# Scores of two key tiles from seven half-width block products in an attention-like tokenizer

## The diff under test

Keys of a pair of tiles are cut in two tile halves and two width halves (K11, K12, K21, K22), the 512 queries in two column halves and two width halves. The 2 x 2 block product (eight products of 128 x 128 keys with 256 query columns) is made as seven products of sums of blocks (the Winograd form of Strassen's scheme), 21 matmuls of 256 columns in place of 24 of the same size (12 of 512). Four of the seven key forms are sums: GpSimd makes them while the keys are projected; they are stored to DRAM and streamed back, 512 KB a pair of tiles and query chunk. One bank gathers a running sum over four products, and ScalarE copies it out after each of the first three; TensorE waits for each copy before it adds the next product. GpSimd subtracts two copies, VectorE makes the four score blocks, GpSimd multiplies three of them by the gate. The gate's ring goes from four buffers to two. Pairs of key tiles are taken from the 13th on, in a circle.

TensorE, per pair of key tiles:

```diff
-                    for i in range(ST):
-                        past(pe, mul_done, M * ST + i - 1)
...
-                            for w, x in split_products(kt_hi[:, k, rows], kt_lo[:, k, rows],
-                                                       x_hi[:, h, k, :], x_lo[:, h, k, :]):
-                                n += 1
-                                mm = pe.matmul(S[i % 2][:, :], w, x, start=n == 1, stop=n == 3 * KD)
-                        mm.then_inc(scores, 1)
...
-                        if i >= 2:
-                            retain(M, i - 2)
+                    for p in range(NG):
...
+                        if not early(n, 2):
+                            pe.wait_ge(raised, raise_count(n - 2, P22_OK))
+                        product(main[:, HALF:CH], 2, 5, start=True)
+                        product(main[:, 0:HALF], 0, 0, stop=False).then_inc(scored, 1)
+                        product(side[:, 0:HALF], 1, 1, start=True)
+                        weigh(0, 0)
+                        if not (early(c, 1) and p < 4):
+                            pe.wait_ge(ks_ld[p % 4], (M * 4 + p // 4 - b) * 16)
+                        pe.wait_ge(snapped, 3 * n + 1)
+                        product(main[:, 0:HALF], "1", 6, stop=False).then_inc(scored, 1)
+                        product(side[:, HALF:CH], "3", 2)
+                        weigh(0, 1)
+                        pe.wait_ge(snapped, 3 * n + 2)
+                        product(main[:, 0:HALF], "0", 3, stop=False).then_inc(scored, 1)
+                        weigh(1, 0)
+                        weigh(1, 1)
+                        pe.wait_ge(snapped, 3 * n + 3)
+                        product(main[:, 0:HALF], "2", 4).then_inc(scored, 1)
```

ScalarE:

```diff
+                        snap(FIRST_OK, slice(0, HALF))
+                        if p == 2 and not early(c, 1):
+                            keep_y(M - 1, 1)
...
+                        snap(SIX_OK, slice(2 * HALF, 3 * HALF))
+                        if not (early(c, 1) and p == 0):
+                            high_p(n, p)
+                        snap(FIVE_OK, slice(HALF, 2 * HALF))
+                        if p == 1 and not early(c, 1):
+                            keep_y(M - 1, 0)
...
+                def high_p(n, p):
+                    s = (p - 1) % 2
+                    for t in range(2):
+                        act.wait_ge(gated, 2 * n - 1 + t)
+                        if t == 1:
+                            act.wait_ge(raised, raise_count(n - 1, P22_OK))
+                        past(act, ret_done, 2 * n - 5 + t)
+                        nc.scalar.activation(p_hi[:, 2 * s + t, :], p32[:, s, t * CH:(t + 1) * CH], ACT.Copy).then_inc(hi_done, 1)
```

VectorE and GpSimd:

```diff
+            def raise_and_gate(n, p):
...
+                dve.wait_ge(scored, score(n - 1, FIVE_OK))
+                dve.wait_ge(fifth, n)
+                nc.vector.tensor_tensor(a_b, side[:, :], a_b, ALU.add).then_inc(raised, 1)
+                dve.wait_ge(scored, score(n - 1, SEVEN_OK))
+                nc.vector.tensor_tensor(c21, main[:, HALF:CH], c21, ALU.add).then_inc(raised, 1)
+                dve.wait_ge(raised, raise_count(n - 1, LOW_OK))
+                nc.vector.scalar_tensor_tensor(c21, main[:, 0:HALF], d, c21, ALU.add, ALU.subtract).then_inc(raised, 1)
+                dve.wait_ge(gate_ld[s], gate_loads(n - 1, p - 1))
+                nc.vector.scalar_tensor_tensor(p22, main[:, 0:HALF], d, gate[:, s, 1, HALF:CH],
+                                               ALU.add, ALU.mult).then_inc(raised, 1)
...
+            def times_gate(n, p):
...
+                pool.wait_ge(raised, raise_count(n - 1, ROW_OK))
+                nc.gpsimd.tensor_tensor(p32[:, s, 0:CH], p32[:, s, 0:CH], gate[:, s, 0, :], ALU.mult).then_inc(gated, 1)
+                pool.wait_ge(raised, raise_count(n - 1, C21_OK))
+                nc.gpsimd.tensor_tensor(p32[:, s, CH:CH + HALF], p32[:, s, CH:CH + HALF], gate[:, s, 1, 0:HALF],
+                                        ALU.mult).then_inc(gated, 1)
...
+                    for p in range(NG):
+                        n = M * NG + p
+                        if not (early(c, 1) and p == 0):
+                            times_gate(n, p)
+                        if not early(M, 1):
+                            if p == 6:
+                                rstds(M - 1)
+                            for at, what in ((8, times_gamma), (10, plus_beta), (12, plus_bias)):
+                                if p in (at, at + 1):
+                                    for j in (2 * (p - at), 2 * (p - at) + 1):
+                                        what(M - 1, j)
+                        pool.wait_ge(snapped, 3 * n + 3)
+                        nc.gpsimd.tensor_tensor(p32[:, p % 2, CH:CH + HALF], p32[:, p % 2, HALF:CH],
+                                                p32[:, p % 2, CH:CH + HALF], ALU.subtract).then_inc(fifth, 1)
```

GpSimd in the projection, beside the low parts of the values that it made before:

```diff
+                    nc.gpsimd.tensor_tensor(S1, K21, K22, ALU.add).then_inc(s_sum, 1)
+                    nc.gpsimd.tensor_tensor(S3, K11, K21, ALU.subtract).then_inc(s_sum, 1)
+                    pool.wait_ge(s_sum, J * 4 + 1)
+                    nc.gpsimd.tensor_tensor(S2, S1, K11, ALU.subtract).then_inc(s_sum, 1)
+                    pool.wait_ge(s_sum, J * 4 + 3)
+                    nc.gpsimd.tensor_tensor(S4, K12, S2, ALU.subtract).then_inc(s_sum, 1)
```

More of the change, by code:

```diff
@@ L9 @@
 GT = 2
-RG = 4
 RP = 4
+FORMS = 7
+FIRST = 12
 EPS = 1e-5
@@ L248, in tokenizer, with score, raise_count, group @@
         END = pr.B * NC
+        FIRST_OK, SIX_OK, FIVE_OK, SEVEN_OK = range(1, 5)
+        ROW_OK, LOW_OK, C21_OK, P22_OK = range(1, 5)
+        def score(n, which):
+            return n * 4 + which
+        def raise_count(n, which):
+            return n * 4 + which
+        def group(p):
+            return (p + FIRST) % NG
         def chunks(eng, b, step):
@@ L316, in project @@
                         sp.dma_start(W["wr"][:, :], ins["ffn_wr"].partition_broadcast(P)).then_inc(pr.sem("wr_ld"), 16)
+                    if not early(c, 1):
+                        store_forms(b, c - 1, J - 1, 1 - h)
                 chunks(sp, b, project)
-                def attend(c, M, h):
[L321 to L329, removed]
+                store_forms(b, NC - 1, (b + 1) * NC - 1, 1)
@@ new lines, in load_forms @@
+                def load_forms(n, p):
+                    sp.wait_ge(scored, score(n - 4, SEVEN_OK))
+                    sp.dma_start(ks[:, p % 4].rearrange("p i f k -> p (i f k)").bitcast(F32),
+                                 scratch["ks"][b, group(p) // 2, group(p) % 2]).then_inc(ks_ld[p % 4], 16)
+                def attend(c, M, h):
+                    for p in range(NG):
+                        n = M * NG + p
+                        if early(c, 1) and p == 2:
+                            sp.wait_ge(st_ks, (b + 1) * NC * 16)
+                        if p + 2 < NG:
+                            if not (early(c, 1) and p < 2):
+                                load_forms(n + 2, p + 2)
+                        elif not is_last(c):
+                            load_forms(n + 2, p + 2 - NG)
+                        if early(c, 1) and p < 2:
+                            sp.wait_ge(s_lo_ok, (b + 1) * NC - 1 + p)
+                        if not early(n, 2):
+                            sp.wait_ge(gated, 2 * n - 2)
+                            sp.wait_ge(raised, raise_count(n - 2, P22_OK))
+                            pr.stand_alone(sp)
+                        sp.dma_start(gate[:, p % 2, :, :], ins["gateT"][c, group(p)]).then_inc(gate_ld[p % 2], 16)
+                        if p == 1 and not (is_last(c) and b == pr.B - 1):
+                            sp.wait_ge(xf_lo, 4 * M + 4)
+                            pr.stand_alone(sp)
+                            past(sp, hw_kept, M - 1)
+                            pr.stand_alone(sp)
+                            if is_last(c):
+                                load_x(b + 1, 0, xp_ld[0])
+                            else:
+                                load_x(b, c + 1, xm_ld)
@@ L337, in load_mn @@
             def load_mn(c, h, last):
[L339 to L342, removed]
+                if early(c, 2):
+                    sp.wait_ge(scored, score((END - 1 + c) * NG - 1, SEVEN_OK))
                 if last:
@@ L358, in _, with keep_y @@
         def _(act):
[L359 to L368, removed]
+            def keep_y(Q, m):
+                if m == 0:
+                    past(act, y_turned, Q)
+                    past(act, st_mnT, Q * 32)
+                    act.wait_ge(ret_done, (Q + 1) * ST)
+                nc.scalar.activation(yT[:, m, :], Y[m][:, :], ACT.Identity,
+                                     bias=W["bo_col"][:, m:m + 1]).then_inc(y_evac, 1)
             def keep_mnT(Q):
@@ L373, in keep_mnT, with high_x, high_v @@
                 for m in range(KD):
-                    nc.scalar.activation(mT_hi[:, m, :], TR[2 + m][:, :], ACT.Copy).then_inc(mnT_hi_ok, 1)
```

(158 more changed lines are left out.)

282 lines of the change are left out of this document (155 added, 127 removed).

## The computation

```python
q = x @ Wq + bq
k = x @ Wk + bk
v = x @ Wv + bv
scores = jnp.einsum('btd,bsd->bts', q, k)
retained = jnp.einsum('bts,bsd->btd', d_gamma_batched * scores, v)
y = retained @ Wo + bo
out = jnp.where(y >= 0, y, prelu_a * y)
```

## Where the time went without the edit

| what | value |
|---|---|
| median of three runs | 2026.91 us (2026.64 to 2030.33) |
| span of the profiled execution | 2025.3 us |
| PE busy | 1961.4 us (97%) |
| DVE busy | 1221.4 us (60%) |
| ACT busy | 692.1 us (34%) |
| POOL busy | 455.3 us (22%) |
| DMA, mean | 124 GB/s, 250.12 MB in all |
| chain that ended last, PE line 676 (value product) | 35% of the span |
| chain that ended last, PE line 691 (scores) | 35% of the span |

### Profiler output for the unedited kernel

One profiled execution on the slowest core, in us unless ns is written; L12 is line 12 of the kernel. 1 busy time (PEld: TensorE's weight loads), 2 busy tenths in 40 slices (PEclk: granted clock), 3 DMA queues, 4 the chain that ended last, 5 costly groups with the idle time before them and its releaser, 6 DMA issues.

```text
span 2025.3 us, 27366 instructions
## 1 busy us (share of the span) xinstructions
PE 1961.4 (97%) x9440; PEld 1621.5 (80%) x9440; DVE 1221.4 (60%) x2246; ACT 692.1 (34%) x1121; POOL 455.3 (22%) x582
## 2 busy tenths in 40 slices
PE   8999999999999999999999999999999999939998
PEld 7888888888888888888888888888887878828897
DVE  5646565665656566766565656565565558867553
ACT  6322222222222225522222222222223547625553
POOL 5202020202202022420120202020120347623442
PEclk9999999999999999999999999999999999969999
DMA  5232433333243433233424333333424559721110
GB/s 158 92 104 91 148 107 124 115 124 130 87 166 100 139 114 126 84 104 125 154 70 162 119 121 114 124 104 125 145 78 157 197 207 313 271 68 55 43 42 32
DMA packets 87841, 250.12 MB, mean 124 GB/s; under 512 B 11696, under 2 KB 32176, under 8 KB 87728
## 3 DMA queue, kind: packets, MB, share of 16 engines
q1 hardware_dynamic: 83296, 240.26, 35.4%
q0 software_dynamic: 3072, 8.44, 1.3%
q10 hardware_dynamic: 1360, 0.01, 0.0%
HBM read 194.05 MB, written 54.62 MB: 123 GB/s over the span
## 4 chain that ended last, share of the span: by engine, by line
PE 91%; DVE 4%; issue 2%; ACT 2%; POOL 1%; DMA 0%; DVEq 0%; ACTq 0%; POOLq 0%
PE bank L676 35%; PE bank L691 35%; PE bank L1658 5%; PE bank L1679 4%; PE bank L834 4%; PE bank L1227 2%; PE bank L646 1%; PE bank L722 1%; PE bank L620 1%; PE bank L630 1%; PE bank L723 1%; PE bank L661 1%; DVE kt L490 1%; PE bank L881 1%; DVE vf L501 0%
## 5 line engine op out<-in xcount | busy, mean ns | idle before, releaser
L691 PE MATMUL bank<-x_hi,kt 128*128 128x512 f32 x2048 | 724.2, 396 | 1.5 <-DVE work L528 1.4
L528 DVE SCALAR_TENSOR_TENSOR work<-bank,d_col,gate 128x512 f32<-128x512 f32 x512 | 384.1, 751 | 553.1 <-PE bank L691 544.0
L405 ACT ACTIVATE p_hi<-work 128x512 fp32r<-128x512 f32 x512 | 324.1, 633 | 1065.3 <-PE bank L676 1020.4
L691 PEld LDWEIGHTS bank<-x_hi,kt 128*128 128x128 f32 x2048 | 384.8, 188 | 90.0 <-DVE work L528 2.5
L676 PE MATMUL bank<-p_hi,v_hi 128*128 128x512 f32 x1024 | 407.5, 398 | 0.3 <-ACT yT L367 0.2
L676 PE MATMUL bank<-p_hi,v_lo 128*128 128x512 f32 x1024 | 404.3, 395 | 0.0
L676 PE MATMUL bank<-p_lo,v_hi 128*128 128x512 f32 x1024 | 403.9, 394 | 0.0
L691 PE MATMUL bank<-x_lo,kt 128*128 128x512 f32 x1024 | 401.0, 392 | 0.0
L516 DVE TENSOR_TENSOR p_lo<-work,p_hi 128x512 fp32r<-128x512 f32 x512 | 367.9, 719 | 29.3 <-ACT p_hi L405 29.2
L579 POOL TENSOR_SCALAR spread<-mv 128x4 f32<-128x4 f32 x16 | 3.9, 242 | 1124.4 <-DVE mv L459 1124.4
L676 PEld LDWEIGHTS bank<-p_hi,v_hi 128*128 128x128 f32 x1024 | 192.2, 188 | 50.4 <-DVE p_lo L516 5.3
(11 more groups left out here) (241 smaller groups left out, 2314.2 us busy)
## 6 DMA issues: line engine op xcount, KB each, us to landing
gate<-in_gateT SPq DMA_DIRECT2D x256, 512.0 KB, 3.6
work<-in_xT SPq DMA_DIRECT2D x32, 512.0 KB, 4.9
scratch_rows<-rows SPq DMA_DIRECT2D x16, 518.0 KB, 3.8
scratch_h<-work SPq DMA_DIRECT2D x16, 512.0 KB, 3.0
scratch_mn<-mn_sb SPq DMA_DIRECT2D x16, 512.0 KB, 6.8
scratch_mT_hi<-mT_hi SPq DMA_DIRECT2D x16, 512.0 KB, 2.7
scratch_mT_lo<-mT_lo SPq DMA_DIRECT2D x16, 512.0 KB, 4.0
gate<-scratch_mn SPq DMA_DIRECT2D x16, 512.0 KB, 4.3
```

Of the source, the lines that this page charges most:

```text
L405: nc.scalar.activation(p_hi[:, i % 2, :], p32[:, i % RP, :], ACT.Copy).then_inc(hi_done, 1)
L528: nc.vector.scalar_tensor_tensor(p32[:, i % RP, :], S[i % 2][:, :], d_col[:, i:i + 1], gate[:, g % RG, j, :], ALU.add, ALU.mult).then_inc( ...
L691: mm = pe.matmul(S[i % 2][:, :], w, x, start=n == 1, stop=n == 3 * KD)
```

## Expected

The prediction took TensorE to bound the kernel and summed 2027 - 68 (TensorE) + 40 (loaded pairs) + 24 (projection) + 12 (output copy) + 8 (first pairs, last chains) = 2043 us, range 1982 to 2105 us.

## Timing with the edit

Slower: a run takes 4.0% more time than it did.

The kernel after takes 2109.65 us (median; 2108.7 to 2111.63) against 2028.35 us for the kernel before, timed beside it: ratio 1.0403, 95% interval 1.0388 to 1.0418. It is 81 us slower. The forecast was 2043 us with a range up to 2105 us: the right direction, but a fifth of the size, and outside the range.

A forecast was written before the change was run, and what follows sets the result against it.

The forecast's parts named there:

- TensorE's saving of at most 68 us: Attention matmuls: a pair of key tiles takes 5.30 us instead of 5.57, so 256 pairs give back at most 68 us.
- The loaded pairs, 40 us: Six of sixteen attention pairs, where GpSimd also does two norm operations: 2.6 us a chunk, some 40 us in 15 chunks.
- The forecast's round: GpSimd's own round in a pair with two norm operations: 5.9 us, 0.6 over TensorE's 5.3.
- a slack of about 1 us: Subtracted from the delay of the six pairs with norm operations, leaving 2.6 us a chunk.
- The projection, 24 us for GpSimd's sums: Projection becomes bound by GpSimd, which gains four sums a chunk: about 1.5 us a chunk, 24 us in 16.
- 8 us for unfilled first pairs and last chains: Start and end of the two batches: unfilled first pairs and last chains cost 8 us.
- The output copy, 12 us: The wait for the second part of keep_y, now behind a copy, costs some 0.8 us a chunk, 12 us.
- The stream should keep up: The doubled stream, near 200 GB/s, should keep up; no time was added for it.

## Afterwards

### Why the forecast had the direction and missed the size

The main cause: GpSimd was busy for only 12.5 of the 91 us of a chunk of 512 queries before. After the change it stands in a loop through four engines that every pair of key tiles closes: copy of the running sum (ScalarE), difference (GpSimd), add (VectorE), gate products (GpSimd), high part (ScalarE). In six of a chunk's sixteen pairs it also does two of the twelve norm operations (gamma, beta and bias of the finished chunk), and in these loaded pairs it became the slowest member: 6.14 us for a round where TensorE needs 5.27. The norm operations cost 66 us: with them cut to two columns the kernel took 2043.87 us in place of 2109.65, and with the same operations only put in another order 2057.45 us. GpSimd's four key sums in the projection cost another 27 us (2082.31 us with them cut to two columns).

The forecast was 16 us slower, the measurement 81. Of the 65 us between them, roughly 26 are the norm operations (40 us forecast, 66 measured), 17 the projections and their hand-overs to attention (32 and 49), 2 the output copy, and some 23 stood in no term. Point by point:

- **TensorE's saving of at most 68 us.** Right in its rate. The forecast had 5.30 us for a pair of key tiles in place of 5.57 us; unloaded pairs measured 5.27 us. With both of GpSimd's loads cut, the kernel took 2014.86 us, under the 2027.96 us of the kernel before. A chunk took 87.5 us there and 90.9 us before, 3.4 us less; the saving of 16 x 0.27 = 4.3 us less some 0.9 us for the late output copy gives the same.
- **The loaded pairs, 40 us.** The mechanism was right (GpSimd's difference, VectorE's add, two gate products and two norm operations in one round), the size was not, and this is the term that failed most: 66 us measured. The forecast's round was 5.9 us; the pairs took 6.14 to 6.42 us in most chunks, the sixth 5.79. It took 0.9 us for a norm operation, which was the mean of the gamma products alone (the beta additions had 1.04 us before), and 0.85 us for the difference. In the loaded pairs they took 1.03 and 1.18 us. The forecast then subtracted a slack of about 1 us once a chunk, which did not show: already the first loaded pair took 6.42 us. The six pairs together took 36.9 us, and 32.1 us with the norm operations cut to two columns, so 4.8 us a chunk came out, not 2.6.
- **Why these operations were slower.** The difference ran while VectorE subtracted for the low part, both with two operands in SBUF. It took 0.72 us at its shortest and 1.18 us beside that subtraction; the subtraction took 0.68 us before and some 1.2 us there. The Trainium skill, page "SBUF — State Buffer", section "SBUF: two separate sides", says that a VectorE operation with two SBUF inputs and a GpSimd operation that reads SBUF exclude each other for the whole instruction. The trace agrees. In an unloaded pair the difference began while the second subtraction was under way: the subtraction kept its usual time (1.29 us for two) and the difference took 0.96 us. In the loaded pair, where GpSimd's operations follow each other without idle time, the two subtractions took 2.37 us. How much of the 66 us is due to this was not measured by a run of its own. The run with the other order gave back 52 us, but in it the difference also fell to 0.77 us, so it does not split the two either.
- **The projection, 24 us for GpSimd's sums, and 8 us for unfilled first pairs and last chains.** Together 32 us; the two projections and their hand-overs lost 49 us (25.3 + 23.6), or some 46 without what belongs to the one execution. The sums' share was fair: 27 us. What was missed is the hand-over. TensorE finished projecting at 885.9 us and its first score matmul began at 897.45 us, because the forms of the first query chunk are finished by VectorE behind the lagging projection:

```profile
885.86 0.28 PE L860 MATMUL bank<-vo_hi,xf 128*128 128x258 f32 x1
897.45 2.29 PE L895 MATMUL bank<-xf,kr 128*128 128x256 f32 x9 [11.31 <-DVE xf L590]
```

  Before the change there was no gap at this place. TensorE then also ran at its lower level for a while: granted clock 0.50 from 897 to 905 us, that is 1.2 GHz. Behind its first pairs the clock plays no part in attention: it was 1.00 from 150 to 350 us, with loaded and unloaded pairs in that stretch.
- **The output copy, 12 us.** Right: with both copies at the end of pair 1 the kernel took 2095.1 us, 14.5 us less.
- **The stream should keep up.** Right: DMA ends no wait of any engine in attention and is 0% of the chain, at 189 GB/s.
- **Not foreseen, some 9 us: two more slow pairs a chunk.** The two pairs before the loaded ones took 5.67 and 5.48 us. In the first, two small GpSimd operations for the norm's reciprocal deviation stand between the gate products and the difference (0.19 and 1.53 us, after 0.35 us of waiting for VectorE), and the difference then starts without waiting for its copy. So it is the same mechanism, with operations that the forecast left out. In the second the difference took 1.34 us; it began while VectorE was in its two subtractions for the low part, which stood behind its operations for the norm. No run leaves either out.
- **Not foreseen, some 14 us: stalls.** In each batch, after the fourth chunk, where the loop over the middle chunks goes back to its head, engines stood with nothing that the profile shows them waiting for: two pairs took 8.94 and 6.37 us in the first batch, 8.30 and 11.41 in the second, in place of 5.3. In the first batch:

```profile
451.03 1.34 PE L895 MATMUL bank<-xf,kr 128*128 128x256 f32 x9 [3.56 <-issue]
451.36 0.69 DVE L610 TENSOR_TENSOR work<-bank,work 128x512 f32<-128x512 f32 x1 [4.05 <-issue]
```

  The two DMA queues that carry instructions moved six packets from 446 to 453 us (packets, MB, share of the 16 engines' time in that window):

```profile
q8 instruction: 2, 0.03, 1.6%
q14 instruction: 4, 0.03, 1.4%
```

  In the 46 us before, they moved five. The kernel before moved none at its return to the head in the first batch (405 to 430 us), and had no stall there. This points at the loading of instructions, 37231 in the trace in place of 27366, but it is not shown: the stalls stay in all five changed kernels, and no run isolates them.

The sum by what was measured: -68 for TensorE, +66 for the loaded pairs, +49 for the projections, +14 for the output copy, +14 for the stalls and +9 for the two further pairs, together +84 us against 81 to 85 us. The 66 and the 14 of the output copy come from runs; the 49 from the stages of the two timelines, and 27 of them from a run; the 68 is the forecast's own term, borne out by the length of a chunk as above; the last 14 and the 9 are read from the timelines alone.

### What to carry to other kernels

When a product is cut so that its partial sums go out and come back while TensorE waits, add up the loop through all engines it passes and compare it with TensorE's time for one step. An engine in such a loop is no longer free however idle it looked: once its own round is longer than that step, other work on it lengthens every step that it falls in. Where that work stands in the order can matter more than how much it is: here one operation of two, moved behind the one that the loop waits for, gave back 52 of 66 us with no work removed. Price that engine's operations beside the neighbours they will meet, not by their mean in the kernel before.

### What the runs showed of the hardware

- Matmuls of 256 columns ran at the rate that the MLP's rows had given: 21 of them and 12 of 512 columns in 5.27 us.
- GpSimd's two-operand product of 512 columns took 1.29 us and the one of 256 columns 0.72 us at best, so a column costs (1.29 - 0.72) / 256 = 2.2 ns and an instruction some 0.15 us. Its copy of four columns per partition took 1.18 us in the projection, as much as a 256-column operation that met VectorE's, and 0.38 to 0.65 us in the last two copies of each projection. Why it was so dear is not shown.
- GpSimd's difference of 256 columns took 0.73 us where it did not meet VectorE's subtraction for the low part (45 of 256), 0.96 us where it met 0.4 us of it (83), 1.18 us at 0.6 us (64) and 1.29 us at 0.8 us (22). These are medians over the kernel after: the longer the two overlapped, the longer it took.
- A gap of 11.3 us at TensorE was followed by a granted clock of 0.50 over the next 8 us. The nine matmuls that came next took 2.29 us, 0.25 us each against 0.12 us otherwise.
